# A two-sided feature network on one core: a longer ring of loads, a ninth pair in seven products, a fourth by transfers, three clips on GpSimd

## The chip, the core and the metric

The kernel runs on one NeuronCore of one Trainium2 chip. The metric is the device time of one execution, in microseconds (us), as the median of several runs. All inputs start in HBM and the result ends there. Inputs, weights and output are float32.

## What is computed

```python
wh = jnp.clip(white_features @ W_ft.T, 0.0, 1.0)   # 512 x 5120 times 5120 x 256
bh = jnp.clip(black_features @ W_ft.T, 0.0, 1.0)
x = jnp.concatenate([wh, bh], axis=1)              # 512 x 512
x = jax.nn.relu(x @ W1.T + b1)                     # W1: 32 x 512
x = jax.nn.relu(x @ W2.T + b2)
evaluation = x @ W3.T + b3
return evaluation * side_to_move[:, None]
```

Nearly all of the work is the first line for both sides: the contraction over 5120.

## The kernel before, in words

**Tiles.** The host lays weights and features side by side in one matrix `packed` of 5120 rows and 1280 columns: 256 of weights, 512 white, 512 black. The 5120 rows are 40 tiles (`KT`) of 128 partitions x 1280, 640 KB each. Two consecutive tiles are a pair; there are 20, numbered 0 to 19.

**Splitting.** TensorE multiplies numbers of the type float32r, which keeps fewer bits. Each tile is therefore split: `high` is the tile rounded to float32r (ScalarE, `split_high`, L266), `low` is what the rounding lost (VectorE, raw minus high, `split_low` at L311, or one instruction for a whole pair at L384). A product is then three matmuls: high by high, high by low, low by high.

**Three kinds of pairs.** The string `PAIRS` (L38) gives one letter per pair.
- `C`: both tiles are split as above and multiplied in `tile` (L442): 24 matmuls of 512 columns for the pair.
- `D`: the low part of the features isn't computed by VectorE. ScalarE writes minus the raw features into `low` (L281, and counts `negated`), and high as ever; then a DMA that GpSimd issues adds the features from HBM on top (L257, an accumulating transfer of 512 KB, counted in `raw_added`). I call it an accumulate. VectorE splits the weights alone (L379). TensorE does the same 24 matmuls, but each tile waits for its accumulate (L527).
- `S`: the pair's 2 x 2 blocks are multiplied in seven products in place of eight (`seven`, L486), 21 matmuls. That needs sums and differences of blocks, called T1 to T4 (512 columns) and S1 to S4 (128). VectorE makes them (`make_sums`, L314: T1 and T3 in one instruction, L328; S3 and S1 in one, L336; then T2, S2, T4, S4 one by one, L322), ScalarE rounds them in two parts of 1280 columns (`split_sums`, L292), and VectorE takes their low parts (L374). The first part holds T1, T3, S3, S1 and needs two steps of `make_sums`, the second holds T2, T4, S2, S4 and needs all six.

**Buffers and waits.** `raw`, `high` and `low` are rings of 8 tiles. SyncE loads tile t into raw once the low part of tile t - 8 is made (L228). ScalarE may write high of tile t once TensorE has used tile t - 8 (L279). `sums` has two buffers.

**Order of the work.** Each engine's program is written out by hand. ScalarE's loop (L295) takes pair p: its two tiles, then, if p is `S` and p + 1 is `D`, also the two tiles of p + 1, and only then the two parts of the sums of p. VectorE's loop (L361) for an `S` pair: all six steps of sums, low of the two tiles, low of the sums in two halves; for `C` and `D` one instruction. TensorE takes the pairs in order.

**The end.** The seven products leave four banks p1, p5, p6, p7 that VectorE combines into `shared` (L390 to L400). The last pair, 19, is multiplied group by group (`grouped`, L530): four groups of 128 outputs, the last in two halves. VectorE adds the shared part to each (L407, `finish`) and clips it to 0..1 (L410) before it turns to the next; TensorE's first layer (`layer1`, L541 to L549) multiplies the clipped blocks, and two tiny layers follow. GpSimd issues 16 small loads of parameters (L261) in one run behind its last accumulate.

## Time and profile before

| | |
|---|---|
| Median of 3 runs | 116.36 us (116.32 to 116.54) |
| The profiled execution: its own time | 116.15 us |
| Its span (first to last instruction) | 114.4 us |
| TensorE busy (matmuls) | 110.7 us, 97% |
| VectorE busy | 102.7 us, 90% |
| ScalarE busy | 70.9 us, 62% |
| GpSimd busy | 14.1 us, 12% |
| Moved by DMA | 29.53 MB, mean 258 GB/s |
| Granted TensorE clock over the span | 0.999 |

How to read it: the difference between an execution's time and its span, 1.75 us here, lies around the instructions. Matmuls overlap, so the busy share of TensorE is no measure of waste; what counts is the distance from the start of one to the start of the next. The same holds on VectorE and ScalarE, where an instruction's row lasts some 0.07 to 0.1 us beyond the start of the next.

### The profile page before, as it was taken

Reading aid. Unit: us, or ns where it says so; the run is one execution under the profiler, and the core shown is the slowest. Engines: PE = TensorE matmul, PEld = TensorE weight load, DVE = VectorE, ACT = ScalarE, POOL = GpSimd, SP = SyncE. Lnnn points to the kernel's source line nnn. Section 1 sums busy time; section 2 is a strip of 40 time slices with the busy share of each in tenths; the row PEclk is TensorE's granted clock in tenths of the full one; section 3 lists DMA queues with packets and bytes.
Section 4 is the critical chain, followed back from the end, with each engine's and each line's share of the span. In section 5 each row is a group of like instructions: output and inputs, shape, how many; then the busy total and the mean of one; then the engine's idle time right before and its main releaser. Section 6 shows DMA issues by size and latency. Waiting matters only on the chain.

```text
span 114.4 us, 1407 instructions
## 1 busy us (share of the span) xinstructions
PE 110.7 (97%) x515; PEld 89.1 (78%) x515; DVE 102.7 (90%) x128; ACT 70.9 (62%) x69; POOL 14.1 (12%) x29
## 2 busy tenths in 40 slices
PE   5999999999999999999999999999999999999982
PEld 2588888888888888888888888888888888788950
DVE  0579799999999999999999999999999999995861
ACT  4446776789689934999906999790770997000000
POOL 2000000000006000023000027993000000000000
PEclk9999999999999999999999999999999999999999
DMA  3999999999989999999999999999880000000000
GB/s 92 310 345 407 424 424 416 412 412 416 412 263 423 297 267 282 369 417 401 229 275 405 416 405 180 240 330 376 315 356 7 0 0 0 0 0 6 0 0 1
DMA packets 7438, 29.53 MB, mean 258 GB/s; under 512 B 1264, under 2 KB 1272, under 8 KB 7432
## 3 DMA queue, kind: packets, MB, share of 16 engines
q1 hardware_dynamic: 6056, 26.22, 58.5%
q0 software_dynamic: 1376, 3.23, 15.0%
q8 instruction: 4, 0.07, 0.2%
q14 instruction: 2, 0.02, 0.0%
HBM read 29.45 MB, written 0.00 MB: 257 GB/s over the span
## 4 chain that ended last, share of the span: by engine, by line
PE 91%; DMA 3%; DVE 2%; issue 1%; ACT 0%; SPq 0%; DVEq 0%
PE acc L438 53%; PE p L484 6%; PE p L483 6%; PE p L482 6%; PE acc L483 5%; PE acc L484 5%; PE acc L482 5%; PE acc L536 4%; DMA raw<-packed 3%; DVE clipped L407 1%; PE p L571 0%; ACT high L266 0%; DVE clipped L410 0%; PE p L553 0%; PE p L546 0%
## 5 line engine op out<-in xcount | busy, mean ns | idle before, releaser
L266 ACT ACTIVATE high<-raw 128x1280 fp32r<-128x1280 f32 (+3 forms) x45 | 44.8, 1031 | 8.3 <-DMA raw<-packed 8.2
L311 DVE TENSOR_TENSOR low<-raw,high 128x1280 fp32r<-128x1280 f32 (+3 forms) x33 | 30.6, 961 | 2.1 <-ACT high L266 1.6
L292 ACT ACTIVATE sums_high<-sums 128x1280 fp32r<-128x1280 f32 x16 | 20.2, 1272 | 16.1 <-DVE sums L336 14.4
L438 PE MATMUL acc<-high 128*128 128x512 f32 (+1 forms) x90 | 27.9, 392 | 0.1
L438 PE MATMUL acc<-high,low 128*128 128x512 f32 (+1 forms) x90 | 27.4, 385 | 0.0
L438 PE MATMUL acc<-low,high 128*128 128x512 f32 (+1 forms) x90 | 26.5, 384 | 0.0
L374 DVE TENSOR_TENSOR sums_low<-sums,sums_high 128x1280 fp32r<-128x1280 f32 x16 | 23.1, 1482 | 0.0
L438 PEld LDWEIGHTS acc<-high 128*128 128x128 f32 x90 | 16.8, 191 | 4.6 <-DVE high L356 0.6
L438 PEld LDWEIGHTS acc<-high,low 128*128 128x128 f32 x90 | 16.9, 190 | 3.4
L438 PEld LDWEIGHTS acc<-low,high 128*128 128x128 f32 x90 | 16.6, 188 | 3.4
L384 DVE TENSOR_TENSOR low<-raw,high 128x2560 fp32r<-128x2560 f32 x5 | 13.9, 2820 | 0.0
L257 POOL DMA_DIRECT2D low<-packed x6 | 5.4, 895 | 63.6 <-ACT low L281 63.6
L328 DVE TENSOR_TENSOR sums<-raw 128x1024 f32<-128x1024 f32 x8 | 9.7, 1217 | 0.4 <-DMA raw<-packed 0.4
L482 PE MATMUL p<-sums_high 128*128 128x512 f32 x24 | 9.3, 389 | 0.0
L483 PE MATMUL p<-sums_low,sums_high 128*128 128x512 f32 x24 | 9.3, 389 | 0.0
L484 PE MATMUL p<-sums_high,sums_low 128*128 128x512 f32 x24 | 9.3, 389 | 0.0
L322 DVE TENSOR_TENSOR sums<-raw,sums 128x512 f32<-128x512 f32 (+1 forms) x16 | 7.1, 483 | 0.0
L322 DVE TENSOR_TENSOR sums<-sums,raw 128x512 f32<-128x512 f32 (+1 forms) x16 | 7.1, 482 | 0.0
L281 ACT ACTIVATE low<-raw 128x1024 fp32r<-128x1024 f32 x6 | 6.3, 1046 | 0.3 <-DMA raw<-packed 0.3
L482 PEld LDWEIGHTS p<-sums_high 128*128 128x128 f32 x24 | 4.5, 188 | 0.9
L483 PEld LDWEIGHTS p<-sums_low,sums_high 128*128 128x128 f32 x24 | 4.5, 188 | 0.9
L484 PEld LDWEIGHTS p<-sums_high,sums_low 128*128 128x128 f32 x24 | 4.5, 188 | 0.9
(78 smaller groups left out, 112.4 us busy)
## 6 DMA issues: line engine op xcount, KB each, us to landing
raw<-packed SPq DMA_DIRECT2D x38, 640.0 KB, 9.2
low<-packed POOLq DMA_DIRECT2D x6, 512.0 KB, 9.2
raw<-packed SPq DMA_DIRECT2D x2, 384.0 KB, 4.3
raw<-packed SPq DMA_DIRECT2D x2, 256.0 KB, 4.1
w_sb<-w1t POOLq DMA_DIRECT2D x1, 64.0 KB, 7.6
w_diag<-w2t POOLq DMA_DIRECT2D x4, 4.0 KB, 6.5
w_diag<-w3t POOLq DMA_DIRECT2D x4, 0.1 KB, 6.5
b_col<-b POOLq DMA_DIRECT2D x4, 0.1 KB, 6.5
```

The costliest lines, as they stand in the source:

```text
L266: nc.scalar.activation(high[:, s, cols], raw[:, s, cols], ACT.Copy).then_inc(high_ready, 1)
L281: nc.scalar.activation(low[:, s, BOTH], raw[:, s, BOTH], ACT.Copy, scale=-1.0).then_inc(negated, 1)
L292: nc.scalar.activation(sums_high[:, b, cols], sums[:, b, cols], ACT.Copy).then_inc(sums_high_ready, 1)
L311: nc.vector.tensor_tensor(low[:, s, cols], raw[:, s, cols], high[:, s, cols].bitcast(f32), ALU.subtract).then_inc(low_ready, 1)
L322: nc.vector.tensor_tensor(dst, in0, in1, op).then_inc(sum_made, 1)
L328: nc.vector.tensor_tensor(t13, raw[:, u:u + 2, BLACK], raw[:, u, BOTH].rearrange("p (i n) -> p i n", i=2), ALU.subtract).then_inc(sum_made, 1)
L374: nc.vector.tensor_tensor(sums_low[:, b, cols], sums[:, b, cols], sums_high[:, b, cols].bitcast(f32), ALU.subtract).then_inc(sums_low_read ...
L384: nc.vector.tensor_tensor(low[:, su:su + 2, :], raw[:, su:su + 2, :], high[:, su:su + 2, :].bitcast(f32), ALU.subtract).then_inc(low_ready, 2)
L438: return nc.tensor.matmul(acc[side * HB + hb][:, cols], w[:, s, hb * P:(hb + 1) * P], x[:, s, start + cols.start:start + cols.stop], start ...
L482: nc.tensor.matmul(to[:, :], w_high, x_high, start=first, stop=False)
L483: nc.tensor.matmul(to[:, :], w_high, x_low, start=False, stop=False)
L484: return nc.tensor.matmul(to[:, :], w_low, x_high, start=False, stop=stop)
```

## The change

- The raw ring grows from 8 to 12 tiles (`RAW_RING`); high and low keep 8. SyncE may load tile t once tile t - 12 is split, and, for an `S` tile, once all its sums are made.
- `PAIRS`: nine pairs `S` (before eight), four `D` (before three), seven `C` (before nine). Pairs 13 and 18 go from `C` to `S`, pair 16 from `S` to `D`: the letters of pairs 12 to 19 were `SCDSSSCC` and are `SSDSDSSC`.
- `sums` has one buffer. The sums lie as S3 T1 S1 T3 S2 T2 S4 T4, so that S2 and T2 are one instruction of 640 columns. The low parts of the pair's two tiles stand between the sums: the first after S3/S1 and T1/T3, the second after S2/T2; T4 and S4 come last. ScalarE's second part of the sums still waits for all of them.
- GpSimd clips the three whole groups; VectorE does the five adds in a row and then the two clips of the last group. `clipped`, `shared` and `u2` lie in memory of `sums` and `raw`.
- The 16 parameter loads go in fours behind each `D` pair's accumulates; TensorE waits for them after pair 19.
- In the last `S` pair TensorE does p5, p7, p6 before the product for c11.

```diff
 RING = 8
-TURNS = KT // RING
+RAW_RING = 12
...
-PAIRS = "CCCCSCCSDSSDSCDSSSCC"
+PAIRS = "CCCCSCCSDSSDSSDSDSSC"
...
-PARAMS_AFTER = 2 * RING
+PARAMS_AT_ONCE = 4
...
+(S3, T1), (S1, T3), (S2, T2), (S4, T4) = (sum_columns(i) for i in range(4))
...
-SUM_STEPS = 6
+SUM_STEPS = 5
...
+            for t in range(RAW_RING, KT):
+
+                sync.wait_ge(low_ready, split_through(t - RAW_RING))
+                if PAIRS[(t - RAW_RING) // 2] == "S":
+                    sync.wait_ge(sum_made, (SEVENS.index((t - RAW_RING) // 2) + 1) * SUM_STEPS)
+                if transferred(t - RAW_RING):
+
+                    sync.wait_ge(negated, transfers_through(t - RAW_RING))
+                sync.dma_start(raw[:, t % RAW_RING, :], packed_v[:, t, :]).then_inc(raw_loaded[t % RAW_RING], 16)
...
+            behind = 0
             for t in range(RING, KT):
                 if transferred(t):
                     gpsimd.wait_ge(negated, transfers_through(t))
                     gpsimd.dma_start(low[:, t % RING, BOTH], packed_v[:, t, BOTH],
                                      accum_op=ALU.add).then_inc(raw_added[t % RING], 16)
-            gpsimd.wait_ge(tile_used, PARAMS_AFTER)
-            for dst, src in param_loads:
-                gpsimd.dma_start(dst, src).then_inc(params_loaded, 16)
+
+                    if t % 2 == 1:
+                        for dst, src in param_loads[behind:behind + PARAMS_AT_ONCE]:
+                            gpsimd.dma_start(dst, src).then_inc(params_loaded, 16)
+                        behind += PARAMS_AT_ONCE
+
+            for g in range(GROUPS - 1):
+                gpsimd.wait_ge(added, g + 1)
+                nc.gpsimd.tensor_scalar(clipped[:, g, :], clipped[:, g, :], 0.0, 1.0, ALU.max,
+                                        ALU.min).then_inc(whole_clipped, 1)
...
             def split_sums(k):
                 b = k % SUM_BUFS
@@ -289,7 +310,7 @@
                     act.wait_ge(tile_used, 2 * SEVENS[k - SUM_BUFS] + 2)
                 for cols, made in zip(SUM_PARTS, PART_MADE):
                     act.wait_ge(sum_made, k * SUM_STEPS + made)
-                    nc.scalar.activation(sums_high[:, b, cols], sums[:, b, cols],
+                    nc.scalar.activation(sums_high[:, b, cols], sums[:, cols],
                                          ACT.Copy).then_inc(sums_high_ready, 1)
...
+                if k > 0:
+
+                    dve.wait_ge(sums_low_ready, k * len(SUM_PARTS))
                 for t in (2 * SEVENS[k], 2 * SEVENS[k] + 1):
-                    dve.wait_ge(raw_loaded[t % RING], loaded(t))
-
...
+                    dve.wait_ge(raw_loaded[t % RAW_RING], loaded(t))
...
+                nc.vector.tensor_tensor(first[:, :, 0:P], a11_a22, a21, ALU.add).then_inc(sum_made, 1)
+
+                nc.vector.tensor_tensor(first[:, :, P:], raw[:, u:u + 2, BLACK],
+                                        raw[:, u, BOTH].rearrange("p (i n) -> p i n", i=2),
+                                        ALU.subtract).then_inc(sum_made, 1)
+
+                dve.wait_ge(high_ready, rounded_through(2 * SEVENS[k]))
+                split_low(2 * SEVENS[k], columns(2 * SEVENS[k]))
 
                 dve.wait_ge(sum_made, k * SUM_STEPS + 2)
-                step(S2, sums[:, b, S1], raw[:, u, UPPER], ALU.add)
+                step(slice(S2.start, T2.stop), sums[:, S1.start:T3.stop], raw[:, u, SINGLES], ALU.add)
+                dve.wait_ge(high_ready, rounded_through(2 * SEVENS[k] + 1))
+                split_low(2 * SEVENS[k] + 1, columns(2 * SEVENS[k] + 1))
 
                 dve.wait_ge(sum_made, k * SUM_STEPS + 3)
-                step(T4, raw[:, v, WHITE], sums[:, b, T2], ALU.subtract)
-
-                dve.wait_ge(sum_made, k * SUM_STEPS + 4)
-                step(S4, raw[:, v, UPPER], sums[:, b, S2], ALU.add)
+                step(T4, raw[:, v, WHITE], sums[:, T2], ALU.subtract)
+
+                step(S4, raw[:, v, UPPER], sums[:, S2], ALU.add)
...
-                    for t in (u, v):
-                        dve.wait_ge(high_ready, rounded_through(t))
-                        split_low(t % RING, columns(t))
...
+            dve.wait_ge(sums_low_ready, len(SEVENS) * len(SUM_PARTS))
+            dve.wait_ge(low_ready, split_through(KT - 1))
             dve.wait_ge(sevens_done, 1)
             dve.wait_ge(p1_copied, 1)
...
+            whole = slice(0, BATCH)
+            add(0, whole, acc[0], 1)
+            add(1, whole, acc[1], 2)
+            add(2, whole, acc[2], 3)
             for i, (cols, bank) in enumerate(last_halves):
-                finish(GROUPS - 1, cols, bank, GROUPS + i)
+                add(GROUPS - 1, cols, bank, GROUPS + i)
+            for i, (cols, bank) in enumerate(last_halves):
+                clip(GROUPS - 1, cols, GROUPS + i)
...
+                if not stop:
+
+                    block_product(c11, of_tile(v, UPPER), of_tile(v, WHITE))
...
                 if stop:
                     last.then_inc(sevens_done, 1)
 
+                    block_product(c11, of_tile(v, UPPER), of_tile(v, WHITE))
+
...
+                    if g < GROUPS - 1:
+                        pe.wait_ge(whole_clipped, g + 1)
+                    else:
+                        pe.wait_ge(clip_done, q + 1)
...
-            pe.wait_ge(params_loaded, PARAMS)
             for g in range(GROUPS - 1):
                 grouped(g, acc[g]).then_inc(group_done, 1)
 
             pe.wait_ge(shared_made, GROUPS + 1)
             for cols, bank in last_halves:
                 grouped(GROUPS - 1, bank, cols, first=True).then_inc(group_done, 1)
+            pe.wait_ge(params_loaded, PARAMS)
             for g in range(GROUPS):
                 last = layer1(g)
             last.then_inc(l1_done, 1)
```

VectorE, near the end of its loop. Before, pair 17 (`S`) and pairs 18 and 19 (`C`):

```order
L328 TENSOR_TENSOR sums<-raw 128x1024 [waits raw_loaded3,raw_loaded2]
L336 TENSOR_TENSOR sums<-raw 128x256
L322 TENSOR_TENSOR sums<-sums,raw 128x512 [waits sum_made]
L322 TENSOR_TENSOR sums<-sums,raw 128x128 [waits sum_made]
L322 TENSOR_TENSOR sums<-raw,sums 128x512 [waits sum_made]
L322 TENSOR_TENSOR sums<-raw,sums 128x128 [waits sum_made]
L311 TENSOR_TENSOR low<-raw,high 128x640 [waits high_ready]
L311 TENSOR_TENSOR low<-raw,high 128x1280 [waits high_ready]
L374 TENSOR_TENSOR sums_low<-sums,sums_high 128x1280 [waits sums_high_ready] x2
L384 TENSOR_TENSOR low<-raw,high 128x2560 [waits high_ready] x2
```

In the change, pair 18 (now `S`) and pair 19:

```order
L355 TENSOR_TENSOR sums<-raw 128x2x128 [waits raw_loaded1,raw_loaded0,sums_low_ready]
L357 TENSOR_TENSOR sums<-raw 128x2x512
L333 TENSOR_TENSOR low<-raw,high 128x640 [waits high_ready]
L343 TENSOR_TENSOR sums<-sums,raw 128x640 [waits sum_made]
L333 TENSOR_TENSOR low<-raw,high 128x1280 [waits high_ready]
L343 TENSOR_TENSOR sums<-raw,sums 128x512 [waits sum_made]
L343 TENSOR_TENSOR sums<-raw,sums 128x128
L395 TENSOR_TENSOR sums_low<-sums,sums_high 128x1280 [waits sums_high_ready] x2
L405 TENSOR_TENSOR low<-raw,high 128x2560 [waits high_ready]
```

The last step of the sums (128 columns) has moved from the sixth place to the seventh, behind both low parts, and one whole pair (the second L384) has become a pair with sums.

ScalarE, the last rows of its loop in the change (pair 18's tiles and sums, pair 19's tiles):

```order
L287 ACTIVATE high<-raw 128x640 [waits tile_used,raw_loaded0]
L287 ACTIVATE high<-raw 128x1280 [waits tile_used,raw_loaded1]
L313 ACTIVATE sums_high<-sums 128x1280 [waits sum_made,tile_used]
L313 ACTIVATE sums_high<-sums 128x1280 [waits sum_made]
L287 ACTIVATE high<-raw 128x1280 [waits tile_used,raw_loaded2]
L287 ACTIVATE high<-raw 128x1280 [waits tile_used,raw_loaded3]
L327 ACTIVATE raw<-p1 128x512 [waits tile_used]
```

The two roundings of pair 19 stand behind the second part of pair 18's sums, as those of a `C` pair behind an `S` pair do in both kernels; what has moved is the instruction that this second part waits for.

VectorE at the end, in the change:

```order
L431 TENSOR_TENSOR sums<-acc,raw 128x512 [waits shared_made,group_done] x3
L431 TENSOR_TENSOR sums<-p,raw 128x256 [waits shared_made,group_done] x2
L436 TENSOR_SCALAR sums<-sums 128x256 [waits added] x2
```

Before, each add was followed by its clip (L407, L410, five times in turn).

## Rows read from the trace of the kernel before

**Rows 1.** The page, part 1: busy us of each engine (share) x instructions.

```profile
PE 110.7 (97%) x515; PEld 89.1 (78%) x515; DVE 102.7 (90%) x128; ACT 70.9 (62%) x69; POOL 14.1 (12%) x29
```

**Rows 2.** The page, part 2: busy share of the DMA engines in 40 slices, tenths.

```profile
DMA  3999999999989999999999999999880000000000
```

**Rows 3.** The chain that ended last: start, us, what, how many instructions.

```profile
47.42 5.44 PE acc L438 x24
```

**Rows 4.** Who waited for whom: total us, times, longest us.

```profile
PEld acc L438 <- DVE low L384: 0.4, 1, 0.4
```

**Rows 5.** VectorE in order of time: start, us, line, operation, count; pairs 8, 9, 18 and on.

```profile
41.80 0.68 DVE L379 TENSOR_TENSOR low<-raw,high 128x512 fp32r<-128x512 f32 x1
42.41 1.22 DVE L328 TENSOR_TENSOR sums<-raw 128x1024 f32<-128x1024 f32 x1
...
43.88 0.88 DVE L322 TENSOR_TENSOR sums<-sums,raw 128x512 f32<-128x512 f32 x2
44.68 0.88 DVE L322 TENSOR_TENSOR sums<-raw,sums 128x512 f32<-128x512 f32 x2
45.49 2.22 DVE L311 TENSOR_TENSOR low<-raw,high 128x640 fp32r<-128x640 f32 x2
47.62 2.88 DVE L374 TENSOR_TENSOR sums_low<-sums,sums_high 128x1280 fp32r<-128x1280 f32 x2
50.43 1.21 DVE L328 TENSOR_TENSOR sums<-raw 128x1024 f32<-128x1024 f32 x1
...
94.84 5.56 DVE L384 TENSOR_TENSOR low<-raw,high 128x2560 fp32r<-128x2560 f32 x2
100.31 0.69 DVE L390 TENSOR_TENSOR u<-p,shared 128x512 f32<-128x512 f32 x1
101.03 0.69 DVE L392 TENSOR_TENSOR shared<-u,p 128x512 f32<-128x512 f32 x1
```

**Rows 6.** ScalarE in order of time, around pairs 4 and 10.

```profile
24.67 5.59 ACT L266 ACTIVATE high<-raw 128x1280 fp32r<-128x1280 f32 x5
...
46.78 1.89 ACT L266 ACTIVATE high<-raw 128x640 fp32r<-128x640 f32 x2
48.57 1.04 ACT L281 ACTIVATE low<-raw 128x1024 fp32r<-128x1024 f32 x1
...
52.79 2.42 ACT L292 ACTIVATE sums_high<-sums 128x1280 fp32r<-128x1280 f32 x2
```

**Rows 7.** The end, in order of time: pair 19's products, last adds, clips, first layer.

```profile
103.29 0.39 PE L536 MATMUL acc<-high 128*128 128x512 f32 x1
...
108.68 0.28 PE L536 MATMUL p<-high,low 128*128 128x256 f32 x1
...
108.89 1.10 PE L546 MATMUL p<-clipped,w_sb 128*32 128x128 f32 x28
...
109.44 0.42 DVE L407 TENSOR_TENSOR clipped<-p,shared 128x256 f32<-128x256 f32 x1
109.97 0.29 DVE L410 TENSOR_SCALAR clipped<-clipped 128x256 f32<-128x256 f32 x1
```

**Rows 8.** GpSimd in order of time: it issues the second accumulate.

```profile
36.15 0.88 POOL L257 DMA_DIRECT2D low<-packed  x1 [0.75 <-ACT low L281]
```

**Rows 9.** DMA queues from 35 to 38 us: packets, MB, share of 16 engines.

```profile
q1 hardware_dynamic: 263, 1.18, 106.7%
...
low<-packed POOLq DMA_DIRECT2D x2, 512.0 KB, 10.5
```

**Rows 10.** DMA queues from 56 to 58 us.

```profile
q0 software_dynamic: 112, 0.40, 100.5%
q1 hardware_dynamic: 8, 0.03, 4.3%
```

**Rows 11.** The page, part 3: GpSimd's DMA queue over the whole span: packets, MB, share.

```profile
q0 software_dynamic: 1376, 3.23, 15.0%
```

**Rows 12.** Groups by line and form: GpSimd's widest operation of its own; the mean in ns is second.

```profile
L249 POOL MEMSET w_diag<- 128x128 f32 x1 | 0.2, 205 | 0.3 <-POOLq L600 0.3
```

More of the change, by code:

```diff
@@ L123, in feature_net_kernel @@
     ACT = mybir.ActivationFunctionType
-    assert KT % RING == 0 and RING % 2 == 0 and SEVENS[0] >= RING // 2 and SEVENS[-1] < LAST - 1
+    assert KT % RING == 0 and RING % 2 == 0 and RAW_RING % 2 == 0 and RAW_RING >= RING
+    assert SEVENS[0] >= RING // 2 and SEVENS[-1] < LAST and len(SEVENS) >= SUM_BUFS
     packed_v = packed.rearrange("(p t) n -> p t n", t=KT)
@@ L147, in feature_net_kernel @@
         zeros = sb("zeros", [P, BATCH], bf16)
-        clipped = sb("clipped", [P, GROUPS, BATCH])
-        shared = sb("shared", [P, GROUPS, BATCH])
-        u2 = sb("u2", [P, BATCH])
+        clipped = sums[:, 0:GROUPS * BATCH].rearrange("p (g n) -> p g n", g=GROUPS)
+        u2 = sums[:, GROUPS * BATCH:SUMS]
+        spare = (KT - RAW_RING) % RAW_RING * ROW
+        shared = raw_flat[:, spare:spare + GROUPS * BATCH].rearrange("p (g n) -> p g n", g=GROUPS)
         w1_sb = sb("w1_sb", [P, GROUPS, L])
@@ L175, in feature_net_kernel @@
         piece_loaded = [[sem(f"piece_loaded{t}_{i}") for i in range(len(a))] for t, a in enumerate(ARRIVALS)]
-        raw_loaded = [sem(f"raw_loaded{s}") for s in range(RING)]
+        raw_loaded = [sem(f"raw_loaded{s}") for s in range(RAW_RING)]
         high_ready = sem("high_ready")
@@ L275, in split_pair @@
                 for t in (2 * p, 2 * p + 1):
-                    s = t % RING
-                    act.wait_ge(raw_loaded[s], loaded(t))
+                    act.wait_ge(raw_loaded[t % RAW_RING], loaded(t))
                     act.wait_ge(tile_used, t - RING + 1)
                     if transferred(t):
-                        nc.scalar.activation(low[:, s, BOTH], raw[:, s, BOTH], ACT.Copy,
+                        nc.scalar.activation(low[:, t % RING, BOTH], raw[:, t % RAW_RING, BOTH], ACT.Copy,
                                              scale=-1.0).then_inc(negated, 1)
-                    split_high(s, columns(t))
+                    split_high(t, columns(t))
             def split_sums(k):
@@ L401, in _, with add @@
                                     ALU.subtract).then_inc(shared_made, 1)
-            def finish(g, cols, bank, done):
+            def add(g, cols, bank, done):
                 dve.wait_ge(group_done, done)
@@ L408, in finish, with clip @@
                                         ALU.add).then_inc(added, 1)
+            def clip(g, cols, done):
                 dve.wait_ge(added, done)
```

64 lines of the change are left out of this document (25 added, 39 removed).

## The prediction

> **What bounds the kernel now.** I read part 1 of the page first: TensorE is busy 97% of the span, VectorE 90%, ScalarE 62% [rows 1]. Then the chain that ended last: it is TensorE nearly throughout, and it gives the price of a matmul: 24 in 5.44 us, so one of 512 columns each 0.227 us [rows 3]. A pair `C` or `D` costs TensorE 5.44 us, a pair `S` 21 x 0.227 = 4.76. Then the DMA row of part 2: the engines are 90% busy or more until slice 30 of 40, some 86 us [rows 2]. Then the waits. In the loop there is just one of TensorE for VectorE, 0.4 us, and it comes at pair 18 [rows 4]; a step from matmul to matmul shows as 0.23 of idle anyway, so the true stall is about 0.15. But it says that VectorE had no lead left there. Last, VectorE in order of time [rows 5], which the sum rests on. From start to start it spends:
> - on `D` 0.61 us (41.80 to 42.41), on `C` 2.74 ((100.31 - 94.84) / 2), on `S` 8.02 (42.41 to 50.43);
> - within `S`: first two steps 1.47, T2 and S2 0.80, T4 and S4 0.81, low of both tiles 2.13, low of the sums 2.81, 1.40 for each half [rows 5].
>
> So `S` saves TensorE 0.68 us and takes 3.3 us more from VectorE than TensorE spends on it; `C` and `D` give that back. VectorE is done with pair 19 at about 100.4, TensorE wants it at 103.1: a margin of 2.7 us is all there is. The reader should see that in this kernel TensorE is the bound with VectorE right behind.
>
> **TensorE's work.** One `C` fewer, one `S` more by the balance (9 `S`, 11 others, before 8 and 12): -3 x 0.227 = -0.68. The stall at pair 18 would go too, -0.15. TensorE alone would want pair 19 at 102.2 (103.07 before, a weight load ahead of [rows 7]).
>
> **VectorE's work.** One `S` more, two `C` fewer, one `D` more: 8.02 - 5.47 + 0.61 = +3.16. In the new order an `S` costs 1.47 + 0.73 (low of the first tile: 2.13 - 1.40) + 0.73 (S2 and T2, 640 columns as the former) + 1.40 + 0.81 + 2.81 = 7.95, 0.07 less, nine times: -0.6. So +2.5, which eats the margin almost to the last. The single buffer costs a wait on its own writes before a pair `S` that follows an `S`, and at the end: the step from 100.31 to 101.03 is such a wait, 0.72 against 0.61 without, so 0.1 each, 0.4 in all [rows 5].
>
> **The wait that moves.** ScalarE works in order, and its second part of the sums waits for the last step, S4. That was done 3.2 us into the pair (43.88 + 0.80 + 0.88 - 42.41) and is now done 5.2 us into it: both low parts, 2.13, stand ahead of it. What is queued behind it on ScalarE is the next pair. ScalarE's steps are 1.17 for 1280 columns and 1.28 till the last is done (five take 5.59) [rows 6]. Three cases:
> - `S` then `C` (pairs 4 and 5, pairs 18 and 19): the two tiles of `C` are rounded at 5.2 + 0.05 + 1.17 + 1.17 + 1.28 = 8.9 us. VectorE is there at 7.95. It waits 0.9, twice: +1.8. Before, the same sum gave 6.9 against 8.02: hidden.
> - `S`, `S`, `D` (pairs 9 and 10, 12 and 13): between the second part of the first `S` and the first part of the second ScalarE does 1.79 for two tiles and 4.22 for the `D` pair (46.78 to 48.57 to 52.79 [rows 6]). Ready at 5.25 + 1.17 + 1.79 + 4.22 + 1.28 = 13.7 us; VectorE wants it at 7.95 + 0.1 + 5.14 = 13.2. +0.5, twice: +1.0.
> - all other `S`: the second half of low of the sums wants its rounding at 6.54, it is there at 5.25 + 1.28 + 0.05 = 6.58: +0.05 to 0.1 each, +0.4.
>
> VectorE's end of pair 19 comes 2.5 + 0.4 + 1.8 + 1.0 + 0.4 = **6.1 us later, near 106.5**, TensorE's demand at 102.2. So TensorE waits for VectorE there, some 4 us, or less by whatever it has already lost elsewhere: a stall of TensorE up to 4 us earlier in the loop is hidden.
>
> **The tail.** The first product of pair 19 starts at 106.55 in place of 103.29: +3.26. From it to the last product it is 5.39 (103.29 to 108.68), and 5.67 to its end at 108.96. Before, the last add began only at 109.44, because VectorE still clipped: 0.48 lost [rows 7]. With the clips of the whole groups on GpSimd that is regained: -0.48. The last clip would start at 106.55 + 5.67 + 0.03 + 0.53 = 112.8 in place of 109.97: +2.8. The four combinations of the seven products now start when pair 19 is split; five steps later, near 109.8, comes the first add, the next two 0.61 apart.
>
> **GpSimd's clips.** No row shows GpSimd clipping. The nearest: its memset of 128 columns takes 0.205 [rows 12]; four of them are 0.8 for 512 columns, and as some of that is fixed, 0.5 is the lower end. VectorE's instruction of 512 columns takes 0.69 [rows 5]; twice that, 1.4, is my upper end. I take 0.8, nearest to the only row of that engine. The three run back to back from 110.5, so the third ends at 112.9. TensorE then has 12 of the 32 little matmuls ahead of its last act, 0.47 at 1.10 for 28 [rows 7], and wanted it by 112.6: +0.3. At 0.5 it costs nothing, at 1.4 it costs 3 x 0.6 more, +2.1. The Trainium skill (GPSIMD Engine Reference, Engine selection) calls one-input operations roughly line-rate there, by which the clip would be hidden and the sum, as an estimate, 0.3 lower; no run here shows it.
>
> **Other edits.** The longer ring moves no byte sooner while the DMA engines are full [rows 2]; it fills a dip in slice 11 and costs nothing by itself, but see the second rival. Two accumulates more: 15.0% of the span for six and the parameters, at most 2.86 us each of all engines [rows 11], +5.7; DMA ends near 92 instead of 86, and pair 19 is rounded after 98. Parameters in fours lie under the loop. The new waits of SyncE for the sums delay issues by up to 2 us, inside a backlog of several loads.
>
> **The sum.** +2.8 + 0.3 = +3.1 on the profiled execution's 116.15 gives 119.25; the median of the runs lies 0.21 above that execution: **119.4 us**.
>
> **Rivals.**
> 1. *Faster: VectorE keeps its margin.* If ScalarE's late rounding and the own waits cost VectorE nothing (I say 3.6), pair 19 is ready at about 102.9. Then the first product comes 0.4 earlier than before, the clips save 0.48, GpSimd's three are spaced by the groups and hidden: 116.36 - 0.9 = 115.5. For it: the work alone is only 2.5 more. Against: the two places `S`, `C` follow from the order of ScalarE's program by arithmetic. At 0.9 us of waits it is a draw, above that a loss. 0.09, and 0.03 for a draw.
> 2. *The accumulates queue behind the loads.* GpSimd issued the second at 36.15 and the first before it [rows 8], yet from 35 to 38 us the engines moved only SyncE's queue, and the two took 10.5 us to land [rows 9]; from 56 to 58 it was the reverse, 100.5% against 4.3% [rows 10]. That reads as service in the order of issue. With twelve slots SyncE is up to four loads further ahead, 4 x 1.57 = 6.3 us: the second, landed by 46.7, would land at 53.0, and TensorE wants its tile 2.7 us after it starts pair 8 at 47.3 [rows 3], at 50.0. Upper end 3 us of stall at pair 8, lower end 0. Up to 4 it is hidden under VectorE's lateness; if pairs 11, 14 and 16 add to it, TensorE is the bound again and the time is 1 to 3 us above mine, 120.5 to 122.5. The Trainium skill (DMA: Bandwidth & Descriptors, Queues, rings and completion order) has each engine go round robin between its queue rows at packet granularity. By that rule an accumulate shares from its issue on, the stall at pair 8 would be 0 and this rival dead; the rows from 35 to 38 us speak against it. The forecast's sum is the same by both. 0.15.
> 3. *GpSimd's clip costs 1.1 us or more:* 0.9 to 1.8 above mine, 120.3 to 121.2. Nothing but my bounds speaks for it. 0.12.
>
> **The numbers.** Forecast 0.61, with 118.4 to 120.2 as its own range (a microsecond of the waits gone; a clip of 1.0). Out of 0.12 on the fast side I leave out most: low end 117.3. High end 122.0, which takes in the third rival and most of the second. A measurement can tell about 0.2% from no change: faster 0.09, same 0.03, slower 0.88.
>
> **What would show it.** VectorE without idle up to the first `S`-`C` place, then 0.9 us idle for ScalarE's high at pairs 5 and 19, 0.5 at pairs 10 and 13 before low of the sums; `S` at 7.95 where nothing waits; VectorE's end of pair 19 at 106 to 107 and an idle TensorE of 1 to 4 us before pair 19; the last add right at the end of its products. I am wrong if TensorE reaches pair 19 without a wait for `low`, if `S` costs VectorE well under 7.9, or if the clips stand in the chain for over a microsecond.

## The result

The changed kernel takes **123.31 us** in the median (122.41 to 123.86), the kernel before on the same chip 116.34 (116.16 to 116.54): a ratio of 1.0593, 95% interval [1.0563, 1.0623]. It is slower by 6.9 us; the forecast was 3.1 slower, and the range ended at 122.0. The direction was right and the size was not.

The profiled execution took 123.55 us with a span of 121.7; before it was 116.15 and 114.4. So 7.3 us of span are to be explained. The four executions of the changed kernel differ by 1.45 us, more than those of the kernel before, and the profiled one is the second slowest. First the page's part 1, the granted clock of part 2 and the chain of part 4, to be held against [rows 1] and [rows 3]. (In these lines PE is TensorE, PEld its weight loads, DVE VectorE, ACT ScalarE, POOL GpSimd and SP SyncE.)

```profile
PE 113.1 (93%) x512; PEld 88.6 (73%) x512; DVE 104.7 (86%) x125; ACT 74.3 (61%) x73; POOL 22.0 (18%) x34
...
PEclk9999999999999999999999999999999999999855
...
DVE 51%; ACT 14%; DMA 11%; issue 9%; SPq 5%; POOL 3%; PE 3%; POOLq 2%; ACTq 1%; DVEq 0%
```

Before, TensorE was 91% of the chain. Now it is 3%, and VectorE is 51%: the bound has moved. Both engines are busy for a smaller share, so the extra time is mostly waiting. And at the end TensorE's granted clock falls, to half in the last two of the 40 slices. Next VectorE in order of time, at the last pair and the end (columns: start, duration, instruction, in brackets the idle time ahead of it and who ended it). It answers to [rows 5] and [rows 7].

```profile
99.58 2.92 DVE L395 TENSOR_TENSOR sums_low<-sums,sums_high 128x1280 fp32r<-128x1280 f32 x2
103.39 2.82 DVE L405 TENSOR_TENSOR low<-raw,high 128x2560 fp32r<-128x2560 f32 x1 [0.89 <-ACT high L287]
106.31 0.69 DVE L414 TENSOR_TENSOR sums<-p,raw 128x512 f32<-128x512 f32 x1
...
109.62 1.89 DVE L431 TENSOR_TENSOR sums<-acc,raw 128x512 f32<-128x512 f32 x3
111.42 0.42 DVE L431 TENSOR_TENSOR sums<-p,raw 128x256 f32<-128x256 f32 x1
112.13 0.42 DVE L431 TENSOR_TENSOR sums<-p,raw 128x256 f32<-128x256 f32 x1 [0.29 <-PE p L570]
112.47 0.80 DVE L436 TENSOR_SCALAR sums<-sums 128x256 f32<-128x256 f32 x2
117.32 0.35 DVE L450 TENSOR_SCALAR l_sb<-p,b_col 128x128 f32<-128x128 f32 x1 [4.04 <-PE p L583]
118.73 0.29 DVE L453 TENSOR_SCALAR l_sb<-p 128x128 f32<-128x128 f32 x1 [1.07 <-PE p L608]
119.77 0.28 DVE L455 TENSOR_TENSOR out_sb<-p,stm_sb 4x128 f32<-4x128 f32 x1 [0.74 <-PE p L613]
```

Up to the end of VectorE's clips its time is close to the forecast: the instruction behind pair 19 starts at 106.31, 6.0 later than before (100.31; forecast 6.1), and the last clip ends at 113.27 (forecast 112.8 + 0.3). Then VectorE sits idle for 4.04 us, waiting for TensorE's first layer. The same stretch on GpSimd and on TensorE shows what TensorE waits for.

```profile
110.41 5.70 POOL L281 TENSOR_SCALAR sums<-sums 128x512 f32<-128x512 f32 x3 [26.94 <-DVE sums L431]
```

```profile
112.48 0.43 PE L583 MATMUL p<-sums,w_sb 128*32 128x128 f32 x8 [0.39 <-POOL sums L281]
114.28 0.43 PE L583 MATMUL p<-sums,w_sb 128*32 128x128 f32 x8 [1.38 <-POOL sums L281]
116.17 1.08 PE L583 MATMUL p<-sums,w_sb 128*32 128x128 f32 x16 [1.46 <-POOL sums L281]
```

GpSimd's three clips end at 116.11, one every 1.9 us; TensorE's last 16 little matmuls start at 116.17, right behind the third. The 7.3 us divide so:
- *Up to VectorE's last clip.* Without GpSimd the second layer's first instruction would start some 0.5 us behind it, as before, at 113.8 in place of 110.78. That is +3.0; forecast 2.8.
- *From there to the first instruction behind GpSimd's third clip and its matmuls.* 117.32 - 113.8 = +3.5; forecast 0.3. Some 0.4 of it is the lower clock of the next point: from the start of the sixteen last matmuls to L450 it is 117.32 - 116.17 = 1.15 us, and 0.71 in e3 (below) at full clock. So +3.1 is GpSimd's.
- *The last small layers.* From L450 to L455 it is 119.77 - 117.32 = 2.45 us; before, L419 to L424 took 112.47 - 110.78 = 1.69. +0.76; forecast 0. With the 0.4 above, the lower clock costs 1.2 us in this execution. TensorE in stretches shows it. The columns are the stretch, its length, TensorE's busy time with the number of matmuls, the granted clock, and the DMA engines' share and GB/s.

```profile
106.00:112.00 6.00, 5.73 (x30) 1.00 0.00 0
112.00:115.00 3.00, 0.95 (x17) 0.93 0.03 5
115.00:118.00 3.00, 1.83 (x19) 0.50 0.00 0
```

Full clock (2.4 GHz) until TensorE has stood nearly idle behind the clips, then the lower level (1.2 GHz). The same sixteen little matmuls took 1.08 us at 116.17, and in e3 at full clock

```profile
116.21 0.64 PE L583 MATMUL p<-sums,w_sb 128*32 128x128 f32 x16 [1.52 <-POOL sums L281]
```

The wait is paid, and then the work behind it is slower.

### The profile page after: what moved, and what is told of

Read it like the earlier page. It is cut to its first block, busy times and chain, and to the rows that moved or that the text cites. A ratio compares the mean times of both kernels' runs of the same rounds, so it can differ in the third digit from the quotient of the medians.

```text
span 121.7 us, 1421 instructions
## 1 busy us (share of the span) xinstructions
PE 113.1 (93%) x512; PEld 88.6 (73%) x512; DVE 104.7 (86%) x125; ACT 74.3 (61%) x73; POOL 22.0 (18%) x34
## 4 chain that ended last, share of the span: by engine, by line
DVE 51%; ACT 14%; DMA 11%; issue 9%; SPq 5%; POOL 3%; PE 3%; POOLq 2%; ACTq 1%; DVEq 0%
DVE low L333 12%; DMA raw<-packed 11%; DVE sums_low L395 9%; DVE sums L343 9%; ACT high L287 9%; DVE sums L357 7%; DVE low L405 7%; SPq L235 3%; ACT low L302 3%; POOL sums L281 3%; DVE low L400 2%; DVE sums L355 2%; ACT sums_high L313 2%; POOLq L136 2%; SPq L233 1%
## 5 line engine op out<-in xcount | busy, mean ns | idle before, releaser
L313 ACT ACTIVATE sums_high<-sums 128x1280 fp32r<-128x1280 f32 x18 | 22.7, 1270 | 21.3 <-DVE sums L343 13.5
L333 DVE TENSOR_TENSOR low<-raw,high 128x1280 fp32r<-128x1280 f32 (+3 forms) x35 | 33.5, 973 | 1.6 <-ACT high L287 1.1
L395 DVE TENSOR_TENSOR sums_low<-sums,sums_high 128x1280 fp32r<-128x1280 f32 x18 | 26.2, 1489 | 0.8 <-ACT sums_high L313 0.8
L469 PE MATMUL acc<-high 128*128 128x512 f32 (+1 forms) x82 | 25.8, 396 | 0.9 <-DMA low<-packed 0.5
L469 PE MATMUL acc<-high,low 128*128 128x512 f32 (+1 forms) x82 | 25.1, 388 | 0.0
L469 PE MATMUL acc<-low,high 128*128 128x512 f32 (+1 forms) x82 | 24.0, 384 | 0.0
L281 POOL TENSOR_SCALAR sums<-sums 128x512 f32<-128x512 f32 x3 | 5.7, 1912 | 26.9 <-DVE sums L431 26.9
L515 PE MATMUL p<-sums_high,sums_low 128*128 128x512 f32 x27 | 10.5, 390 | 0.0
L514 PE MATMUL p<-sums_low,sums_high 128*128 128x512 f32 x27 | 10.5, 389 | 0.0
L405 DVE TENSOR_TENSOR low<-raw,high 128x2560 fp32r<-128x2560 f32 x3 | 8.4, 2824 | 1.8 <-ACT high L287 1.8
L302 ACT ACTIVATE low<-raw 128x1024 fp32r<-128x1024 f32 x8 | 8.4, 1044 | 0.0
L343 DVE TENSOR_TENSOR sums<-sums,raw 128x640 f32<-128x640 f32 x9 | 7.4, 820 | 0.0
## 6 DMA issues: line engine op xcount, KB each, us to landing
raw<-packed SPq DMA_DIRECT2D x38, 640.0 KB, 13.3
```

The lines of the kernel that those rows point to most:

```text
L302: nc.scalar.activation(low[:, t % RING, BOTH], raw[:, t % RAW_RING, BOTH], ACT.Copy, scale=-1.0).then_inc(negated, 1)
L313: nc.scalar.activation(sums_high[:, b, cols], sums[:, cols], ACT.Copy).then_inc(sums_high_ready, 1)
L333: nc.vector.tensor_tensor(low[:, s, cols], raw[:, t % RAW_RING, cols], high[:, s, cols].bitcast(f32), ALU.subtract).then_inc(low_ready, 1)
L343: nc.vector.tensor_tensor(dst, in0, in1, op).then_inc(sum_made, 1)
L395: nc.vector.tensor_tensor(sums_low[:, b, cols], sums[:, cols], sums_high[:, b, cols].bitcast(f32), ALU.subtract).then_inc(sums_low_ready, 1)
L405: nc.vector.tensor_tensor(low[:, su:su + 2, :], raw[:, ru:ru + 2, :], high[:, su:su + 2, :].bitcast(f32), ALU.subtract).then_inc(low_ready, 2)
```

## The experiments

Eleven more kernels ran. All ratios are to the kernel before, on the same chip as each kernel; e5 is a probe that ran once and has no ratio.

| kernel | median, us | ratio, 95% interval |
|---|---|---|
| the change | 123.31 | 1.0593 [1.0563, 1.0623] |
| e1: VectorE clips | 120.87 | 1.0378 [1.0331, 1.0426] |
| e2: second low part last | 120.92 | 1.0397 [1.0347, 1.0447] |
| e3: old pairs | 122.34 | 1.0544 [1.0485, 1.0602] |
| e4: ring of 8 | 123.21 | 1.0605 [1.0564, 1.0646] |
| e6: e1 and e2 | 118.26 | 1.0210 [1.0166, 1.0253] |
| e7: e1, e2 and e3 | 117.77 | 1.0114 [1.0084, 1.0144] |
| e8: e6 with another string | 115.97 | 0.9962 [0.9938, 0.9987] |
| e9: before, clips on GpSimd | 118.58 | 1.0222 [1.0162, 1.0281] |
| e10: e1 and e3 | 120.97 | 1.0407 [1.0384, 1.0431] |
| e12: e6, both low parts last | 119.46 | 1.0268 [1.0228, 1.0307] |

**e1, the clips back on VectorE.** In the changed kernel:

```diff
-            for g in range(GROUPS - 1):
-                gpsimd.wait_ge(added, g + 1)
-                nc.gpsimd.tensor_scalar(clipped[:, g, :], ...)
...
-            add(0, whole, acc[0], 1)
-            add(1, whole, acc[1], 2)
-            add(2, whole, acc[2], 3)
+            for g in range(GROUPS - 1):
+                add(g, whole, acc[g], g + 1)
+                clip(g, whole, g + 1)
```

> The changed kernel, but VectorE clips the whole groups, each right behind its add, as the kernel before did. In the changed kernel the last add starts at 112.13 us and GpSimd's third clip ends at 116.1; the first layer's last row waits for it. Theory: three clips of 1.9 us in a row on GpSimd are what my sum lacked. VectorE's clips then run from 109.6 to 114.6 (five adds and clips as spaced before: 0.80 and 0.35), so the end comes about 2.3 us plus part of the slower clock at the end (0.76) earlier: 120.5 to 121.0 us, against 123.3. Rival (the loss lies in the loop, the clips are hidden behind something else): within 0.5 us of 123.3.

Measured 120.87, 2.4 us less, inside the expected range. VectorE's last rows are

```profile
114.60 0.29 DVE L432 TENSOR_SCALAR sums<-sums 128x256 f32<-128x256 f32 x1
115.41 0.35 DVE L445 TENSOR_SCALAR l_sb<-p,b_col 128x128 f32<-128x128 f32 x1 [0.52 <-PE p L575]
116.34 0.29 DVE L448 TENSOR_SCALAR l_sb<-p 128x128 f32<-128x128 f32 x1 [0.58 <-PE p L600]
117.10 0.28 DVE L450 TENSOR_TENSOR out_sb<-p,stm_sb 4x128 f32<-4x128 f32 x1 [0.47 <-PE p L605]
```

The idle 4.04 is 0.52 again, and the small layers take 117.10 - 115.41 = 1.69, as before: the fallen clock came with the wait and went with it. VectorE makes the three clips itself, and its last one ends at 114.89, 1.6 later than in the change (113.27). So of the 3.5 + 0.76 = 4.3 us, 2.7 come back in the profiled execution and 2.4 in the medians.

**e2, the second tile's low part behind T4 and S4.**

```diff
                 step(slice(S2.start, T2.stop), ...)
-                dve.wait_ge(high_ready, rounded_through(2 * SEVENS[k] + 1))
-                split_low(2 * SEVENS[k] + 1, columns(2 * SEVENS[k] + 1))
                 step(T4, raw[:, v, WHITE], sums[:, T2], ALU.subtract)
                 step(S4, raw[:, v, UPPER], sums[:, S2], ALU.add)
+                dve.wait_ge(high_ready, rounded_through(2 * SEVENS[k] + 1))
+                split_low(2 * SEVENS[k] + 1, columns(2 * SEVENS[k] + 1))
```

> The changed kernel, but in a pair in seven products the low part of the second tile stands behind T4 and S4 and not ahead of them, so that the sums are complete 1.3 us sooner (3.9 us into the pair, not 5.2). Theory: ScalarE's second rounding of the sums, and all that is queued behind it, is what stops VectorE: its waits of 0.9 us at pairs 5 and 19 and of 0.4 at pairs 10 and 13 go, and VectorE pays about 0.1 us more a pair for T4's wait on its own operand. VectorE ends pair 19 about 2 us earlier, and the time falls by about 2 us, to 121.2. Rival (VectorE is late by its work alone, the ninth pair): no wait goes that matters, and the 0.1 us a pair makes it 0.5 to 1 us slower, 124.

Measured 120.92, 2.4 us less (1.9 between the profiled executions). No instruction of VectorE waits for ScalarE at pairs 5 and 19 or for the rounded sums any more, and its last low part starts and ends 1.8 us earlier:

```profile
101.56 2.82 DVE L404 TENSOR_TENSOR low<-raw,high 128x2560 fp32r<-128x2560 f32 x1
104.47 0.69 DVE L413 TENSOR_TENSOR sums<-p,raw 128x512 f32<-128x512 f32 x1
```

The price is small and as expected: a pair `S` takes 8.09 us from start to start (20.60 to 28.69), where in the change it takes 7.99 without waits.

**e3, the old string of pairs.** `PAIRS = "CCCCSCCSDSSDSCDSSSCC"`, and the parameters in sixes.

> The changed kernel with the string of pairs of the kernel before (eight in seven products, three by transfers; parameter loads in sixes). Theory: VectorE has 2.5 us less work but meets three places where a pair in seven products is followed by a plain one (pairs 4, 12 and 17), 0.9 us of wait each, so its end of pair 19 falls by only about 1 us; TensorE has three matmuls more, GpSimd's clips stay. 122.5 to 123.2. Rival (the ninth pair and the fourth by transfers are the cause): at least 2.5 us less, 120.8 or lower.

Measured 122.34, a shade below the expected 122.5 to 123.2. VectorE's instruction behind pair 19 starts at 105.25, 1.1 earlier than in the change. VectorE waits at three places now, in place of two:

```profile
DVE low L405 <- ACT high L287: 2.7, 3, 0.9
```

**e4, the ring of 8.** `RAW_RING = 8`.

> The changed kernel with the raw ring at 8 tiles again. Theory: the ring is neither cost nor gain, for the DMA engines are full with either, and VectorE's chain sets the end: within 0.5 us of 123.3. The accumulates start about 4.5 us after their issue with four loads queued or with eight. Rival (accumulates queue behind the deeper backlog): the waits of TensorE for accumulates vanish and the time falls by 1 us or more.

Measured 123.21 against 123.31: no cost and no gain of the longer ring shows here.

**e5, GpSimd's clip by itself.** In the kernel before, in GpSimd's idle start:

```diff
+            nc.gpsimd.memset(probe[:, :], 0.5).then_inc(probed, 1)
+            n = 1
+            for cols in (512, 512, 256, 128, 512):
+                gpsimd.wait_ge(probed, n)
+                nc.gpsimd.tensor_scalar(probe[:, 0:cols], probe[:, 0:cols], 0.0, 1.0, ALU.max,
+                                        ALU.min).then_inc(probed, 1)
+                n += 1
+            gpsimd.wait_ge(probed, n)
+            nc.gpsimd.tensor_scalar_max(probe[:, :], probe[:, :], 0.0).then_inc(probed, 1)
```

> The kernel before, plus work of GpSimd alone in its idle start: a memset of 128x512, then clips (max and min in one instruction) of 512, 512, 256, 128 and 512 columns of a scratch tensor, then one instruction with max alone. Theory: GpSimd's own rate sets the 1.91 us of a clip, about 3.7 ns a column, so 1.9 us for 512 columns here too, with VectorE idle, 1.0 for 256 and 0.5 to 0.6 for 128; with one operation instead of two it is about half, 0.9 to 1.1. Rival: 1.91 us was the price of working beside a busy VectorE, and alone 512 columns take 0.5 to 0.8 us. A second rival for the last one: a column costs the same with one operation as with two, 1.9 us again. The kernel's time stays that of the kernel before within 0.3 us, since POOL waits for nothing and nobody waits for it there.

The groups of GpSimd's instructions, by shape (busy us, mean ns of one):

```profile
L260 POOL TENSOR_SCALAR probe<-probe 128x512 f32<-128x512 f32 x3 | 6.1, 2027 | 0.3
...
L264 POOL TENSOR_SCALAR probe<-probe 128x512 f32<-128x512 f32 x1 | 1.8, 1770 | 0.1
L260 POOL TENSOR_SCALAR probe<-probe 128x256 f32<-128x256 f32 x1 | 1.3, 1342 | 0.1
...
L260 POOL TENSOR_SCALAR probe<-probe 128x128 f32<-128x128 f32 x1 | 0.6, 634 | 0.1
L256 POOL MEMSET probe<- 128x512 f32 x1 | 0.5, 529 | 0.1
```

The first clip of 512 columns ran while VectorE had nothing to do until its first load at 3.66 us:

```profile
1.79 1.93 POOL L260 TENSOR_SCALAR probe<-probe 128x512 f32<-128x512 f32 x1
```

That is the 1.91 of the changed kernel: the price is GpSimd's own and not contention with VectorE. The second, with VectorE busy nearly throughout, took 1.92 and the last 2.23, from which the mean of 2.03 comes; what lengthened the last was not looked into. The price grows with the columns (0.63 for 128), though 256 cost 1.34 and not the 1.0 I expected. One operation in place of two saves only 0.15 to 0.3 (1.77 against 1.92 and the mean), so the second rival was nearer than the theory: most of the cost is per column and not per operation on it. A memset of 512 columns takes 0.53, a quarter of a clip. The kernel took 116.51 us in its one run, before 116.18.

**e9, only the clips moved, in the kernel before.** VectorE adds all the groups and clips the last one; GpSimd clips three.

```diff
+            for g in range(GROUPS - 1):
+                gpsimd.wait_ge(added, g + 1)
+                nc.gpsimd.tensor_scalar(clipped[:, g, :], clipped[:, g, :], 0.0, 1.0, ALU.max,
+                                        ALU.min).then_inc(whole_clipped, 1)
```

> The kernel before with one part of the change alone: GpSimd clips the three whole blocks, VectorE adds all and clips the last group's halves. Theory: 1.91 us a clip decides. The first add ends at 105.5, the clips then end at 107.5, 109.4 and 111.4, against a last clip at 110.26 before, and eight products follow the third instead of four: layer 2 is reached 1.5 us later, 117.8 to 118.1 us in all; with TensorE idle long enough for a lower granted clock at the last small layers up to 0.8 more, 118.7. Rival, as I had forecast it: a clip of 0.8 us, and then the last half is last and VectorE's tail is 3 x 0.43 shorter: no later than before, 115.6 to 116.4 us.

Measured 118.58 (117.97 to 119.72), profiled span 116.2. In order of time:

```profile
105.99 5.76 POOL L265 TENSOR_SCALAR clipped<-clipped 128x512 f32<-128x512 f32 x3 [27.39 <-DVE clipped L412]
```

```profile
111.81 0.64 PE L558 MATMUL p<-clipped,w_sb 128*32 128x128 f32 x16 [1.52 <-POOL clipped L265]
```

One part of the change is enough to make the kernel before slower by 2.2%, with the same 1.9 us a clip as in the changed kernel. Here the adds come 1.36 apart (0.6 in the changed kernel, where all groups wait for VectorE), so each clip falls further behind. The profiled execution is the fastest of four, with a mean granted clock of 0.991; the other three had 0.976 or 0.977 and took 0.4 to 1.8 us longer. Their instructions were not traced, so how much of that is the clock isn't shown. In the profiled one the sixteen matmuls ran at full clock.

**e6, e1 and e2 together.**

> The change with two parts taken back at once: VectorE clips behind each add, and the second tile's low part comes last again. Alone they gave 2.4 each. Theory: they lie one behind the other, so both come off nearly whole: 118.5 to 119.1 us. What is left of the 7 us is what the pairs' new string costs VectorE and the sums in one buffer. Rival: the pair's waits only trade places with TensorE's end, and the second takes off less than 1 us: 119.8 to 120.4.

Measured 118.26, slightly under what I expected: the two parts add nearly whole, 3.8 points of ratio together against 2.1 and 2.0 alone. Taken back one after the other they are 2.1 from the clips and 1.7 from the second low part.

**e10, e1 and e3 together.** The change with VectorE's clips and the old pairs.

> The change with the old string of pairs (8 in seven products, 3 by transfers) and VectorE's clips: what is left of it is the low parts between the sums, the steps in one instruction, one buffer of sums and the ring of 12. Theory: the order of the low parts alone costs some 4.5 us, because where S follows C the low part waits for ScalarE 0.9 us, and each low part ahead of the sums' last step holds the rounding of the sums back: 120.8 to 121.4 us, so that pairs and clips together cost only 2 of the 7. Rival: the order costs what the undoing of it alone gave, 2.4 us, and the rest was the string's: 118.7 to 119.3.

Measured 120.97, in the theory's range; the rival is out. VectorE's instruction behind pair 19 starts at 105.30, still 5.0 later than before, and its waits for ScalarE are 0.90 at three pairs `C` behind an `S` and 1.39 at a pair `D`.

**e7, all three taken back.** As e6, with the string of e3.

> The change with three parts taken back: the clips, the second tile's low part, and the string of pairs (8 in seven products and 3 by transfers again). What is left of it: the first low part between the sums, S2 and T2 in one step, one buffer of sums, a ring of 12. Theory: the new string costs VectorE's end only a little, because what it saves TensorE (1 us) was never on the path behind VectorE: 117.7 to 118.1 us, 0.3 to 0.6 under the kernel with two parts taken back (118.26). Rival: with VectorE's waits gone the string's saving of TensorE counts, and the old string is slower by up to 0.5: 118.4 to 118.8.

Measured 117.77, in the theory's range, but not by its reason. VectorE's instruction behind pair 19 starts at 101.66, 2.2 earlier than in e6 (103.84), so the new string does cost VectorE's end; the time falls by only 0.5 because TensorE is now the later one: its first product of pair 19 starts at 104.50, 1.2 after the kernel before (103.29). From e10 to e7 only the second low part moves, and the ratio falls by 2.9 points; from e1 to e6, with the new string, the same edit gives 1.7. With the low part between the sums the old string is no better than the new one (1.0407 and 1.0378), without it it is 1.0 better (1.0114 and 1.0210): the edits aren't independent, and the string's price shows only when the waits are gone. What is left against the kernel before is 1.1%. TensorE waits 0.8 us for the low part of the sums there and 0.4 for a high part of ScalarE, each once, together the 1.2; VectorE waits 1.0 at one `D` pair:

```profile
PE p L507 <- DVE sums_low L390: 0.8, 1, 0.8
PE acc L463 <- ACT high L283: 0.4, 1, 0.4
```

```profile
DVE low L395 <- ACT high L283: 1.0, 1, 1.0
```

Before, TensorE's matmuls wait for neither, and VectorE 0.3 at that `D` pair. Which of the edits still in it (one buffer, S2 and T2 in one step, the first low part between the sums, the parameters behind the accumulates, the order of the last seven products) makes the waits wasn't separated. e8 below has all of these edits and is no slower than the kernel before.

**e12, e6 with the first tile's low part behind the sums too.**

> The kernel with two parts taken back (118.26), and now the first tile's low part too comes only behind the sums' steps. Theory: between the sums' first two steps and the next the low part of the first tile does cover VectorE's wait for ScalarE, since it needs only ScalarE's first rounding and gives way for none of the sums; last, both low parts hold back the low part of the sums by nothing but reach TensorE 1.5 us later: 119.3 to 119.8 us. Rival: any low part between the sums only delays the rounding of the sums, and without it the time falls again by 0.5 to 1 us, to 117.3 to 117.8.

Measured 119.46, in the theory's range and 1.2 us above e6. The two ran on different chips: the ratios differ by 0.6 points, and their intervals overlap a little. The traces agree on the direction: the instruction behind pair 19 starts at 105.04, in e6 at 103.84. So of the two low parts the first is well placed between the sums and the second is not.

The reason is another than I gave. VectorE's waits for ScalarE are no longer than in e6 (1.4 us in all, 1.7 there). But a pair `S` takes 8.21 us (20.07 to 28.28) in place of 8.09 (19.98 to 28.07):

```profile
34.09 1.22 DVE L353 TENSOR_TENSOR sums<-raw 128x1024 f32<-128x1024 f32 x1
35.34 0.82 DVE L339 TENSOR_TENSOR sums<-sums,raw 128x640 f32<-128x640 f32 x1
```

The step for S2 and T2 reads what the step right ahead of it wrote, and starts 1.25 us behind that one's start; the low part that stands there in e6 starts after 1.13 (93.19 to 94.32) and needs nothing of it. 0.12 nine times is 1.1 us, nearly the whole difference: what the low part covers is VectorE's wait for its own result.

**e8, another string for e6**: `PAIRS = "CCCCSCCSDCSCSDSSSDSC"`, eight `S` and three `D`, and at the end

```diff
-                add(g, whole, acc[g], g + 1)
-                clip(g, whole, g + 1)
...
+            add(2, whole, acc[2], 3)
+            add(3, last_halves[0][0], last_halves[0][1], 4)
+            clip(2, whole, 3)
+            clip(3, last_halves[0][0], 4)
+            add(3, last_halves[1][0], last_halves[1][1], 5)
+            clip(3, last_halves[1][0], 5)
```

> A version that the findings point to: VectorE clips, the second low part last, and another string of pairs, CCCCSCCSDCSCSDSSSDSC (8 in seven products, 3 by transfers, and an S directly behind D or behind another S where it can be), with the last group's first half added ahead of the third clip. Theory: VectorE's end sets the time, and this string ends VectorE's low part of pair 19 at 101 to 101.5 us, where before it ended at 100.3 and with two parts taken back at 103.8; TensorE then ends level with VectorE: 115.8 to 116.4 us, no more than 0.4 under the kernel before and perhaps level with it. Rival: the order of work behind that pair is decided by ScalarE's rounding of the sums, which the string does not move: 117.5 to 118.1, as with the old string.

Measured 115.97 (115.3 to 116.33, 12 runs), ratio 0.9962 [0.9938, 0.9987]: 0.4% faster than the kernel before (the interval allows 0.1 to 0.6), and the best of all. Its chain is TensorE's again, and in the loop TensorE waits for no low part, no sum and no accumulate:

```profile
PE 95%; DVE 2%; issue 1%; DVEq 0%
```

VectorE's last low part of a pair, the instruction behind it and its last clip:

```profile
98.52 2.82 DVE L400 TENSOR_TENSOR low<-raw,high 128x2560 fp32r<-128x2560 f32 x1
101.48 0.69 DVE L409 TENSOR_TENSOR sums<-p,raw 128x512 f32<-128x512 f32 x1
...
109.54 0.29 DVE L431 TENSOR_SCALAR sums<-sums 128x256 f32<-128x256 f32 x1
```

TensorE's first product of pair 19, against 103.29 in [rows 7]:

```profile
103.15 0.39 PE L568 MATMUL acc<-high 128*128 128x512 f32 x1
```

The last clip is at 109.54, 0.43 ahead of [rows 7]. Of that 0.14 is there when pair 19 begins, as much as the stall that the kernel before has at pair 18; the other 0.3 is the tail's.

## Why the prediction missed

**The step that failed is the price of GpSimd's clip.** It is the term "GpSimd's clips" of the sum, +0.3 us. The forecast took 0.8 us for 512 columns from four memsets of 128 columns [rows 12], with 1.4 as the upper end from twice VectorE's instruction. It measured 1.91 in the kernel and 1.93 in e5 beside an idle VectorE. Both bounds were false ones: a memset reads nothing and takes 0.53 for 512 columns, and nothing ties GpSimd's time to VectorE's, which clips 512 in 0.43. The term was +3.1 us in place of +0.3. The prediction's own working would have given 119.4 + 3 x 1.11 = 122.7 us with the measured price, already above the range. The rival that pointed there (a clip of 1.1 or more) had 0.12 and at most 1.8 us. An unseen operation on the last path deserved a wider price. One of the signs that the prediction had named for being wrong came true: the clips stand in the chain for over a microsecond, 3% of 121.7 us. The Trainium skill (GPSIMD Engine Reference, Engine selection) calls one-input operations roughly line-rate on GpSimd; this case's rows don't agree, with 1.91 us for what VectorE does in 0.43.

**The second miss is the clock.** That a wait of TensorE at the end would lower its granted clock and so stretch what follows was in no term: +1.2 in the profiled execution (0.4 in the sixteen matmuls, 0.76 in the small layers). In e1, without the wait, the layers take 1.69 again. In e2 and e4, which keep both long waits of TensorE (1.35 to 1.46 each), the clock falls to 0.50 as well. In e3 GpSimd clips just as slowly, but TensorE has only one long wait (1.52), since its products end later; the clock stays at 1.00 from 115 to 118 us and the layers take 118.62 - 116.92 = 1.70.

**The direction was no luck.** Of its 3.1 us 2.8 come from VectorE's end, and that part held row by row.

**VectorE's end of pair 19:** forecast +6.1, measured +6.0 (106.31 against 100.31). Its parts, from start to start:
- *The work*: an `S` takes 7.99 us where nothing waits (34.82 to 42.81), forecast 7.95, and 8.10 when an `S` follows (43.41 to 51.51), the 0.1 forecast for the single buffer.

```profile
34.82 0.42 DVE L355 TENSOR_TENSOR sums<-raw 128x256 f32<-128x256 f32 x1
...
42.81 0.69 DVE L400 TENSOR_TENSOR low<-raw,high 128x512 fp32r<-128x512 f32 x1
43.41 0.42 DVE L355 TENSOR_TENSOR sums<-raw 128x256 f32<-128x256 f32 x1
...
51.51 0.42 DVE L355 TENSOR_TENSOR sums<-raw 128x256 f32<-128x256 f32 x1
```

- *`S`, then `C`*: 0.9 us of idle at pairs 5 and 19, forecast and measured; e2 takes them away.

```profile
DVE low L405 <- ACT high L287: 1.8, 2, 0.9
```

- *`S`, `S`, `D`*: 0.5 twice was forecast, 0.41 measured, at 57.16 and again at 74.32.

```profile
57.16 2.90 DVE L395 TENSOR_TENSOR sums_low<-sums,sums_high 128x1280 fp32r<-128x1280 f32 x2 [0.41 <-ACT sums_high L313]
```

- *All other `S`*: 0.4 was forecast for them together. The two halves of the low part of the sums take 2.84 us at such a pair (39.97 to 42.81) in place of 2.81, so this small term was too high.

From the start of pair 4 to the instruction behind pair 19 VectorE takes 85.9 us (20.37 to 106.31), before 80.0 (20.28 to 100.31). Of the 5.9 between them 2.9 are the four waits for ScalarE and 0.4 the single buffer's; the rest, 2.6, is work, forecast 2.5. That the order of the low parts makes the waits is shown by e2, and with the old pairs by e10 and e7.

**TensorE's demand.** It was to want pair 19 at 102.2 and wait some 4 us there, less by what it had lost before. The row in front of pair 19 shows only 0.70 (`PE` at 106.27), below the 1 to 4 us that the prediction named as its sign. TensorE had lost the rest earlier, in smaller stalls: 0.33 at 32.23 and 0.48 at 75.86 behind VectorE and 0.46 at 66.30 for an accumulate have rows, others show only as single steps between matmuls that are up to 0.3 longer. That changes nothing at the end, since VectorE's time decides, as foreseen.

**The tail.** The last clip was to start at 112.8; the last two start from 112.47 and end at 113.27, forecast 113.1. That step held, and was overtaken by GpSimd.

**The rival of the accumulates is out.** It had them wait behind up to four loads more, 6.3 us. In the changed kernel GpSimd issues the first two at 34.93 and 36.73, and the window of the DMA queues from 35 to 38 us reads

```profile
q1 hardware_dynamic: 270, 1.24, 101.6%
...
raw<-packed SPq DMA_DIRECT2D x2, 640.0 KB, 16.0
low<-packed POOLq DMA_DIRECT2D x2, 512.0 KB, 10.2
```

and from 39 to 43 us

```profile
q0 software_dynamic: 127, 0.52, 64.9%
q1 hardware_dynamic: 141, 0.64, 41.4%
```

These two accumulates land after 10.2 us, before after 10.5 [rows 9], though the loads issued in this window take 16.0. On the page, over the whole run, a load takes longer to land too, an accumulate does not:

```profile
raw<-packed SPq DMA_DIRECT2D x38, 640.0 KB, 13.3
low<-packed POOLq DMA_DIRECT2D x8, 512.0 KB, 9.0
```

Before these were 9.2 and 9.2, and in e4, with the ring as the only difference, 8.6 and 8.9. With a longer backlog of loads the accumulates come through as soon as ever, so they don't queue behind it. TensorE waits for one 0.5 us in all. The Trainium skill (DMA: Bandwidth & Descriptors, Queues, rings and completion order) has the engines go round robin between queues; from 39 us the rows agree with it. For the first microseconds after the issue, when only SyncE's queue moves, its rule alone is not what the rows show, and no run here tells what holds the accumulate then.

**The rival that VectorE keeps its margin** is out by the waits above.

## What to carry to other kernels

- An operation moved to another engine must be priced by a row of that operation on that engine, measured by itself if need be. A memset's row is no price for arithmetic, and at the end of a kernel there is nothing to hide it.
- When two engines are close, find who rounds, copies or converts for the second one, and count when its input is ready and what stands behind it in its queue. Here one low part moved two steps up cost 2.0 us and with the old pairs 3.4 (e1 to e6, e10 to e7), through ScalarE, which is only 61% busy.
- Edits to such a schedule are not additive: take them back one at a time and together. The change had one edit that cost nothing (the ring) and one that helped (the first low part between the sums), beside two that gave 2.4 us each when taken back alone. Taken back in turn, the 5.9 points are 2.1 for the clips, 1.7 for the second low part, 1.0 for the string of pairs and 1.1 for the rest.
- A number inside its expected range can hide a wrong reason: in e7 and e12 the time came out as expected, and the rows named another cause.

## What the hardware showed that I had not expected

- GpSimd's time for max and min in one instruction, float32, 128 partitions: 0.63 us for 128 columns, 1.34 for 256, 1.91 to 2.23 for 512; max alone 1.77. With VectorE idle 512 took 1.93, with it busy 1.92 and 2.23 (e5). VectorE needs 0.43 for 512.
- TensorE's granted clock went to half, from 1.00 over 106 to 112 us to 0.50 over 115 to 118, after a stretch from 112 to 115 in which TensorE was busy 0.95 of 3 us. In e3 and in e9's profiled execution it had one wait of 1.52 in place of two of 1.4 to 1.5, and the sixteen little matmuls still ran in 0.64. From one execution of a kernel to the next the mean granted clock differs, 0.971 to 0.986 in the four of the change.
- An accumulate lands 8.9 to 9.0 us after its issue whether the ring holds 8 tiles (e4) or 12, while the loads' own time goes from 8.6 to 13.3.
